# Routed experts: two experts' rows fetched in the routing stage, the shared expert's projection split by token halves, and another order of the tables of ranks

**Profile.** How to read it: one execution, slowest core, us unless ns; L and a number is a source line. 1 busy time by engine, 2 the same in 40 slices (tenths; PEclk the granted TensorE clock), 3 DMA queues, 4 the chain that set the end, 5 groups by cost and what they waited for, 6 DMA issues and landing times. The chain is left out here.

```text
span 2801.7 us, 36019 instructions
## 1 busy us (share of the span) xinstructions
PE 2473.4 (88%) x11974; PEld 1521.5 (54%) x11974; DVE 1552.2 (55%) x4128; ACT 1038.6 (37%) x2022; POOL 702.0 (25%) x902
## 2 busy tenths in 40 slices
PE   6897899979899998899958867989999999968989
PEld 3234677634788885777622332255566666732255
DVE  6767233366577678233467647845535363547844
ACT  2463122223444443122214622631455363623621
POOL 2123577600000003477611230200112121230200
PEclk8898999989999999999968986999999999986989
DMA  4331355520000001355621021101100000021101
GB/s 141 116 132 53 105 159 167 180 64 30 16 12 13 16 11 47 106 160 161 183 76 40 18 79 53 45 23 43 33 8 18 8 18 8 1 79 52 45 23 43
DMA packets 100196, 180.83 MB, mean 65 GB/s; under 512 B 28384, under 2 KB 53488, under 8 KB 99386
## 3 DMA queue, kind: packets, MB, share of 16 engines
q1 hardware_dynamic: 76914, 119.62, 14.3%
q0 software_dynamic: 18432, 44.11, 5.4%
q10 hardware_dynamic: 4680, 14.94, 1.4%
HBM read 133.76 MB, written 52.53 MB: 66 GB/s over the span
## 5 line engine op out<-in xcount | busy, mean ns | idle before, releaser
L898 ACT ACTIVATE e<-ps 128x1024 f32<-128x1024 f32 (+3 forms) x384 | 296.3, 810 | 330.4 <-PE ps L815 329.5
L795 PE MATMUL ps<-ks,qs 96*128 96x512 bf16 (+3 forms) x768 | 256.7, 381 | 100.5 <-DMA ks<-scratch_k_parts 61.7
L916 DVE CUSTOM_DVE_ANT_0 ps<-ps,mask 128x128 f32<-128x128 f32 (+3 forms) x512 | 243.8, 505 | 65.2 <-PE ps L795 65.1
L782 POOL TENSOR_SCALAR_AFFINE_SELECT e<-e 128x256 f32<-128x256 f32 x256 | 106.2, 419 | 569.0 <-ACT e L898 568.3
L1469 PE MATMUL ps<-expert_w_in,xt 128*128 128x352 f32 x768 | 239.7, 462 | 0.0
L815 PE MATMUL ps<-qs,ks 99*128 99x512 bf16 (+3 forms) x768 | 212.9, 342 | 22.2 <-DMA qs<-neg 16.2
L1430 POOL DMA_INDIRECT scratch_expert_out<-y,to_row x192 | 200.9, 1047 | 89.6 <-issue 54.5
L795 PEld LDWEIGHTS ps<-ks,qs 96*128 96x128 bf16 x768 | 71.6, 101 | 277.0 <-DVE raw L916 92.4
L1118 POOL DMA_INDIRECT rows<-scratch_expert_in,from_row x192 | 186.8, 973 | 95.3 <-issue 43.3
L834 PE MATMUL ps<-e,v 128*17 128x512 f32 (+3 forms) x1536 | 189.8, 511 | 3.1 <-issue 1.3
L918 DVE TENSOR_REDUCE raw<-ps 128x1 f32<-128x512 f32 x256 | 175.8, 687 | 20.5 <-PE ps L795 17.2
(11 more groups left out here) (290 smaller groups left out, 4623.1 us busy)
## 6 DMA issues: line engine op xcount, KB each, us to landing
expert_w_in<-in_expert_w_in SPq DMA_DIRECT2D x64, 352.0 KB, 3.7
scratch_expert_out<-zero ACTq DMA_DIRECT2D x24, 512.0 KB, 3.8
expert_w_out<-in_expert_w_out SPq DMA_DIRECT2D x64, 176.0 KB
choices<-scratch_expert_out SPq DMA_DIRECT2D x10, 1024.0 KB, 6.4
qs<-scratch_q_parts SPq DMA_DIRECT2D x152, 64.0 KB, 2.2
scratch_q_parts<-q SPq DMA_DIRECT2D x18, 256.0 KB
ks<-scratch_k_parts SPq DMA_DIRECT2D x24, 192.0 KB, 3.0
w<-in_diff_w SPq DMA_DIRECT2D x4, 1027.0 KB, 4.8
```

Source lines behind the costliest of these rows:

```text
L795: nc.tensor.matmul(ps[:, at:at + w], qs[0:ROWS, h * T + i * P:h * T + (i + 1) * P], keys, start=True, stop=True).then_inc(ready.sem, 1)
L898: nc.scalar.activation(e[:, g % e_ring, :, 0:w], k.ps[:, bank:bank + 2, 0:w], ACT.Exp).then_inc(e_ready.sem, 1)
L916: nc.vector.tensor_tensor_reduce(bank, bank, mask[:, BANK - w:BANK], 1.0, -3.0e38, ALU.add, ALU.max, best).then_inc(freed.sem, 1)
```

**Starting point.**

| what | before |
|---|---|
| median of 3 runs | 2804.91 us (2800.39 to 2815.7) |
| profiled execution, its own time | 2803.46 us |
| span of the profile | 2801.7 us |
| TensorE (PE) busy | 2473.4 us, 88% |
| VectorE (DVE), ScalarE (ACT), GpSimd (POOL) busy | 55%, 37%, 25% |
| mean granted clock of TensorE | 0.932 |
| 298 to 306 us (first experts stage, its start) | PE busy 1.66 of 8.00 us, POOL 5.73 |
| 306 to 530 us (its middle) | PE busy 223.21 of 224.00 us, POOL 165.64 |
| 530 to 574 us (its end) | PE busy 24.40 of 44.00 us, DVE 22.70, POOL 19.37 |

**Reference program.**

```python
x = x + _L0_attn_a_ref(_layernorm(x), ...)
x = x + _L0_ffn_ref(_layernorm(x), ...)      # here
x = x + _L0_attn_b_ref(_layernorm(x), ...)
x = x + _L0_ffn_ref(_layernorm(x), ...)      # and here
...
def _moe_block(x2d, wg_router, w_gate, w_up, w_down, ws_gate, ws_up, ws_down):
    scores = softmax(x2d @ wg_router.T)
    topk_w, topk_idx = top_k(scores, 6)
    topk_w = topk_w / (sum(topk_w, axis=-1, keepdims=True) + 1e-20)
    flat_idx = topk_idx.reshape(-1)
    pos_in_e = (rank of each choice within its expert)
    valid = pos_in_e < C                      # C = 384
    safe_pos, vmask = where(valid, pos_in_e, 0), valid[:, None]
    xe = zeros((E, C, D)).at[flat_idx, safe_pos].add(x2d[tok_id] * vmask)
    g, u = einsum("ecd,edf->ecf", xe, w_gate), einsum("ecd,edf->ecf", xe, w_up)
    ye = einsum("ecf,efd->ecd", silu(g) * u, w_down)
    y_tok = ye[flat_idx, safe_pos] * vmask
    y = sum(y_tok.reshape(T, 6, D) * topk_w[..., None], axis=1)
    return y + silu(x2d @ ws_gate) * (x2d @ ws_up) @ ws_down
```

**Change tried.** The rows of experts 0 and 1 are fetched in the routing stage. The shared expert's units go by token half first, so that the hidden units of the first half of the tokens are complete after four units; their down projection stands ahead of the list, in other PSUM banks, and that of the second half behind it. In the experts stage, tables 0, 1 and 2 are loaded at experts 29, 30 and 31, between the weight loads on the same queue, and added by VectorE behind the multiplication of those experts; table 4 is added before table 3, and table 5 last as before.

```diff
@@ route_stage
-    DOWN = [7, 3, 4, 5]
+    DOWN = [7, 0, 3, 4]
-    units = [(m, n) for m in range(NS) for n in range(2)]
+    units = [(m, n) for n in range(2) for m in range(NS)]
+    FETCHED = 2
@@ gpsimd
             pool.wait_ge(rows_ready.sem, rows_ready.at(1))
-            ex.fetch_rows(nc.gpsimd, 0)
+            for e in range(FETCHED):
+                ex.fetch_rows(nc.gpsimd, e)
@@ tensor
             for u in range(EARLY, len(units)):
                 unit(u)
 
+            def make_down(n):
+                for i in (2 * n, 2 * n + 1):
+                    for m in range(NS):
+                        last = nc.tensor.matmul(k.ps[:, DOWN[n], (i % 2) * D:(i % 2 + 1) * D], act_t[:, m, i * P:(i + 1) * P],
+                                                w_out[:, m, :], start=m == 0, stop=m == NS - 1)
+                last.then_inc(down.sem, 1)
+
+            pe.wait_ge(hidden.sem, hidden.at(len(units) // 2))
+            for n in range(2):
+                make_down(n)
+
             pe.wait_ge(lanes_found.sem, lanes_found.at(1))
             pe.wait_ge(scaled.sem, scaled.at(NT))
             for n in range(N):
...
             last.then_inc(listed.sem, 1)
 
             pe.wait_ge(hidden.sem, hidden.at(len(units)))
-            for n in range(NT // 2):
-                for i in (2 * n, 2 * n + 1):
-                    for m in range(NS):
-                        last = nc.tensor.matmul(k.ps[:, DOWN[n], (i % 2) * D:(i % 2 + 1) * D], act_t[:, m, i * P:(i + 1) * P],
-                                                w_out[:, m, :], start=m == 0, stop=m == NS - 1)
-                last.then_inc(down.sem, 1)
+            for n in range(2, NT // 2):
+                make_down(n)
@@ experts_stage, sync
                 ex.load_in(sp, e)
                 sp.wait_ge(down.sem, down.at(e - 1))
                 ex.load_out(sp, e)
-                if e == E0 - 2:
-                    load_choice(0)
-            for r in range(1, K0 - 1):
+                if e >= E0 - 3:
+                    load_choice(e - E0 + 3)
+            for r in range(3, K0 - 1):
                 load_choice(r)
@@ gpsimd
-            for e in range(1, AHEAD):
+            for e in range(fetched_early, AHEAD):
                 ex.fetch_rows(nc.gpsimd, e)
@@ vector
                 if e < E0:
                     multiply(e)
-                if e >= E0 - 1:
-                    add_choice(e - E0 + 1)
-            for r in range(2, K0 - 1):
+                if E0 - 3 <= e < E0:
+                    add_choice(e - E0 + 3)
+            for r in range(K0 - 2, 2, -1):
                 add_choice(r)
```

More of the change, by code:

```diff
@@ L1365, in route_stage, with experts_stage @@
         down.base += NT // 2
-def experts_stage(k, layer, ex):
+    return FETCHED
+def experts_stage(k, layer, ex, fetched_early):
     nc, d = k.nc, k.dram
@@ L1596, in layer_moe @@
             norm_stage(k, k.x, k.xn, preload=load)
-            route_stage(k, layer, wr, w_in, w_out, ex)
-        experts_stage(k, layer, ex)
+            fetched_early = route_stage(k, layer, wr, w_in, w_out, ex)
+        experts_stage(k, layer, ex, fetched_early)
 def dense_experts_stage(k, wr, br):
```

**After the run.** The kernel needs nearly the same time, 0.35% less.

| what | before | after |
|---|---|---|
| median | 2804.93 us (2800.39 to 2815.7) | 2795.80 us (2790.12 to 2805.48) |
| ratio, 95% interval | | 0.9965 (0.9955 to 0.9974) |
| profiled execution, span | 2803.46, 2801.7 us | 2792.47, 2790.7 us |
| PE busy | 2473.4 us | 2477.8 us |
| rows of an expert, issue to landing, longest | 5.5 us | 8.0 us |

The kernel is 9.1 us faster, a gain of 0.35%. The time lies inside the forecast range; the gain is half of the 18.9 us that were forecast. The profiled run after is a quick one among its runs, 3.3 us under their median.

A forecast was written before the change was run, and what follows sets the result against it. TensorE was taken to set the pace mid-stage, with gains where it waits at the ends. About 20 us saved at the starts, less 1 to 2 us lost to the tables, gave 2786 us, range 2777 to 2797.

The forecast's parts named there:

- The starts: Start of each experts stage: TensorE gets expert 1's rows sooner, saving 10.2 us in each mixture.
- one chain: Stage start: list starts unchanged, GpSimd's six issues from 284.14 end near 291.7, next stage begins about 5.9 us earlier.
- The tables: End of each experts stage: stalls from the tables, partly regained, lose 0 to 2 us in each mixture.
- the list of what table 0's transfer would meet: Expert 30: table 0 takes 6.4 us, there near 535; gate/up weights, wanted at 534.48, come a little later.
- The wait for the weights: At expert 30: TensorE stalls 1 to 3 us for gate/up weights queued behind table 0.
- What was regained: Behind the last expert: fewer tables left there give back about as much as the stalls at expert 30.

**Why the prediction was right in direction, with half of the forecast gain.**

The forecast was 2786 us, with a range from 2777 to 2797; 2795.80 was measured, against 2804.93 before. The main cause of the gain is that TensorE gets to work sooner at the start of each experts stage: with that part of the change alone the kernel took 2789.08 us against 2806.62, ratio 0.9936. The main cause of its being half as large as forecast is the new order of the tables, with which the ratio is 0.9965. A gain of over 0.5% had been given a chance of 0.71; the gain of 0.35% fell into the band that had been given 0.25.

**The starts: nearly right in size, not in mechanism.** It was forecast that fetching two experts' rows early and moving half of the shared projection into TensorE's gap would save 10.2 us in each mixture. From the start of the list to expert 30 the trace of the changed kernel shows 9.8 and 9.6 us saved, that of the kernel with the start alone 8.1 and 8.3. But the forecast treated the two parts as one chain: GpSimd's first issue where it was, at 284.14, and the experts stage 5.9 us earlier, as soon as its six issues were over. The stage began 5.1 us earlier (297.85 to 292.76), and that this is near the forecast is luck, because two errors met. The list took 4.24 us with no idle time of TensorE ahead of it, instead of 6.37 behind 7.03 us of idle time, so the issues began 2.2 us sooner than forecast and were over at 289.4. And the block did not end with them: GpSimd's drain ended at 292.5. So the early fetch, which hides the row wait, also holds the block; with the projection split and only one expert's rows fetched early it began at 289.00. Each part alone removes most of the same loss: the early fetch alone gave ratio 0.9941, the projection by halves alone 0.9952, both 0.9936.

**The tables: the term that was mis-sized.** The forecast put the loss at the ends at 0 to 2 us in each mixture: stalls at the weights queued behind table 0 and at VectorE's adds, and about as much regained. The two traces show 0.9 and 4.1 us lost there. By the runs, the new order of the tables alone made the kernel 5.4 us slower (2812.01 against 2806.62, ratio 1.0020), and in the whole change it stands for the difference between 0.9965 and 0.9936, some 8 us; the intervals are wide enough for both to be the same. The step that failed is the list of what table 0's transfer would meet. It named the weights of expert 30 and left out the rows of expert 31, which GpSimd asks for in the same three microseconds. TensorE waited 2.85 and 3.84 us for those rows and then worked at a lower clock for a while (0.76 of full speed from 526 to 533 us). With the rows fetched one expert sooner and everything else of the change kept, the wait was gone and the kernel took 2787.69 us, ratio 0.9942; the two ends together took 95.3 us, as long as before the change (95.7), so that what the forecast had listed came to nearly nothing, the lower end of its 0 to 2 us. The wait for the weights, which had been forecast, is there as well, at 1.00 and 0.61 us; it shows only once the longer wait is away.

In the stretch from 520 to 526 us of the changed kernel the 16 DMA engines were busy to 92%:

```profile
520.00:526.00 6.00, 3.25 (x15) 2.37 (x13) 1.92 (x2) 1.81 (x4) 4.10 (x5) 1.00 0.92 318
```

(The columns are the stretch, its length, the busy time of PE, PEld, DVE, ACT and POOL with counts, the granted clock, the share of the DMA engines and GB/s.) The fetched rows and the table are on different queues. Of the three fetches the last one, asked for 0.3 us behind the table, landed 7.2 us after its issue, at 526.0 and so behind the table itself (524.7); with no table beside them these three fetches took 3.4 to 3.9 us. The Trainium skill, "DMA: Bandwidth & Descriptors", section "SWDGE vs HWDGE vs iDMA", says that GpSimd's DMAs and those of the hardware queues feed different internal queues of each engine, which serves them in turn. The landing times agree in so far as being on another queue did not keep the rows out of the table's way; why so small a fetch came in behind the whole table no run here shows.

**What was regained.** One point of the forecast was right in kind: with fewer tables behind the last expert, GpSimd's last scatters meet no add. Before the change two of expert 30's three scatter issues took 2.96 and 2.02 us beside VectorE's adds, after it 0.99 each. The Trainium skill, "GPSIMD Engine Reference", section "Specifications", names the interfaces to SBUF that GpSimd shares with VectorE, with contention when VectorE has two SBUF inputs; these adds have two, and the rows agree. Part of this only moved: beside the earlier add of table 0 one scatter issue of an earlier expert now took 2.05 us, and 2.35 in the second mixture. The rest was too little to pay for the wait.

**What stays open.** The two traces give the stages 14.4 us, while the spans differ by 11.0 and the medians by 9.1. The other 3.4 us lie in the rest of the kernel. In the traces of the three kernels without the split projection this rest took 2207.1 to 2208.7 us, in those of the four kernels with it 2208.9 to 2212.1. With one trace of each kernel, whether that is chance or a small cost of the split stays open.

**What to carry to other kernels.**

Before moving a large transfer earlier, list every small transfer that is issued within its duration and that an in-order engine waits for, on all queues, not only those behind it on its own. When two parts of a change remove the same wait, price each against what the other leaves; a sum of both is too much. Work that an engine issues last in a block should be priced with the engine's drain, not with its last issue.

**What the runs showed of the hardware.**

GpSimd's drain at the end of the first routing stage ended about 4 us after the start of its last indirect DMA: 3.96 us before the change (286.94 to 290.9, unseen behind the projection), 4.03 after it, 4.05 with the early fetch alone, 3.80 with the halves alone, 4.14 with both, and 4.18 with the rows fetched one expert sooner. That is what a fetch takes to land (median 3.8 to 3.9 us), so the drain looks like a wait for landing; nothing here tells that apart from the engine's own work.

After the longer waits at the starts TensorE ran at the lower of its two levels, 1.2 of 2.4 GHz. After 5.06 us without a matmul, turning six blocks took 1.51 us; after 1.05 us it took 0.85. The granted clock from 293 to 301 us of the changed kernel was 0.67 of full speed. With both parts of the start, gate and up of expert 0 took 4.50 and 4.56 us in one trace and 6.09 and 5.96 in another, with the early fetch alone 3.72 in both mixtures. That difference of 1.6 and 1.4 us is, within 0.2 us, what the first start saved more than the second (9.8 and 9.6 us against 8.1 and 8.3), so the lower level gives back part of what the split gains.
